# W2's low parts on VectorE, and G split two fields at a time

## The diff under test

VectorE, not GpSimd, makes the low parts of W2, four fields at a time, ahead of its splits of these fields of G. ScalarE's copies and VectorE's subtractions of G take two fields (1024 columns) per instruction; the seventh field of the last round goes alone. The semaphores rise by two. The order of the matmuls and their waits stay.

```diff
@@ gpsimd @@
-            for b, groups in enumerate(GROUPS):
-                cols = len(groups) * M
-                pool.wait_ge(w2h_ready, b + 1)
-                nc.gpsimd.tensor_tensor(w2l[b % 2][:, 0:cols],
-                                        w2[:, groups[0]:groups[-1] + 1, :].rearrange("p f m -> p (f m)"),
-                                        w2h[b % 2][:, 0:cols].bitcast(fp32), ALU.subtract).then_inc(w2l_ready, 1)
@@ scalar @@
             def highs(r, n, first=False, last=False):
-                for i in range(n):
+                for i in range(0, n, 2):
+                    two = min(2, n - i)
                     if i % FG == 0:
...
                     if not first:
-                        act.wait_ge(g_used, r * ROUND + (i + 1 - ROUND))
-                    nc.scalar.copy(gh[i], G[:, bass.ds(r * ROUND + i, 1), :].rearrange("p f b -> p (f b)")
-                                   ).then_inc(gh_ready, 1)
+                        act.wait_ge(g_used, r * ROUND + (i + two - ROUND))
+                    nc.scalar.copy(w1h[:, i * B:(i + two) * B],
+                                   G[:, bass.ds(r * ROUND + i, two), :].rearrange("p f b -> p (f b)")
+                                   ).then_inc(gh_ready, two)
@@ vector @@
             def g_low(r, n, first=False, last=False):
-                for i in range(n):
-                    dve.wait_ge(gh_ready, r * ROUND + (i + 1))
-                    nc.vector.tensor_tensor(gl[i], G[:, bass.ds(r * ROUND + i, 1), :].rearrange("p f b -> p (f b)"),
-                                            gh[i].bitcast(fp32), ALU.subtract).then_inc(gl_ready, 1)
+                for i in range(0, n, 2):
+                    two = min(2, n - i)
+                    if i % FG == 0:
+                        cols = min(FG, n - i) * M
+                        dve.wait_ge(w2h_ready, r * (ROUND // FG) + (i // FG + 1))
+                        nc.vector.tensor_tensor(w2l[i // FG][:, 0:cols], w2[:, bass.ds(r * ROUND + i, cols // M), :]
+                                                .rearrange("p f m -> p (f m)"), w2h[i // FG][:, 0:cols].bitcast(fp32),
+                                                ALU.subtract).then_inc(w2l_ready, 1)
+                    dve.wait_ge(gh_ready, r * ROUND + (i + two))
+                    nc.vector.tensor_tensor(w1l[:, i * B:(i + two) * B],
+                                            G[:, bass.ds(r * ROUND + i, two), :].rearrange("p f b -> p (f b)"),
+                                            w1h[:, i * B:(i + two) * B].bitcast(fp32), ALU.subtract).then_inc(gl_ready, two)
```

## What the kernel has to compute

```python
x0 = xk = e                                   # (512, 39, 16)
for W in (f0, f1, f2):                        # 39*39 or 39*128 rows, 128 columns
    z = einsum('bfd,bgd->bfgd', x0, xk).reshape(b, f * g, d)
    cur = einsum('bpd,pm->bmd', z, W)
    outs.append(cur); xk = cur
z = concatenate(outs, axis=1).sum(-1)         # (512, 384)
h = concatenate([z, dense_ctx], axis=1)
h = maximum(h @ W_top1 + b_top1, 0)
h = maximum(h @ W_top2 + b_top2, 0)
y = h @ W_top3
```

## Where the time went without the edit

| | before |
|---|---|
| median of 3 runs | 669.23 us |
| the profiled execution | 668.1 us, span 666.1 us |
| TensorE matmuls busy | 641.0 us (96%) |
| VectorE busy | 531.3 us (80%) |
| ScalarE busy | 430.1 us (65%) |
| GpSimd busy | 518.0 us (78%) |
| VectorE splits of G, line 718, 39 of them | 33.2 us busy, mean 921 ns |
| TensorE in the chain that ended last | 81% |

### Its profile

How to read it: one execution, slowest core, us unless ns; L and a number is a source line. 1 busy time by engine, 2 the same in 40 slices (tenths; PEclk the granted TensorE clock), 3 DMA queues, 4 the chain that set the end, 5 groups by cost and what they waited for, 6 DMA issues and landing times.

```text
span 666.1 us, 13157 instructions
## 1 busy us (share of the span) xinstructions
PE 641.0 (96%) x2571; PEld 471.4 (71%) x2571; DVE 531.3 (80%) x1691; ACT 430.1 (65%) x1375; POOL 518.0 (78%) x527
## 2 busy tenths in 40 slices
PE   6599999999999999999999899999999999999888
PEld 5466777777777777777777677777777777874663
DVE  2657978888887889798979788788979897975892
ACT  2454677676666767666677666676766667785661
POOL 6768888888888888888888798888888965666330
PEclk8889999999999999999999999999999999998999
DMA  6445404040403122130304040403112030200000
GB/s 196 137 122 189 130 6 139 3 140 2 140 3 120 24 86 57 48 94 21 122 12 131 2 141 2 128 16 88 55 58 85 25 116 6 77 1 0 1 0 0
DMA packets 31648, 45.36 MB, mean 68 GB/s; under 512 B 7081, under 2 KB 14748, under 8 KB 31378
## 3 DMA queue, kind: packets, MB, share of 16 engines
q1 hardware_dynamic: 26002, 43.90, 21.0%
q0 software_dynamic: 5632, 1.31, 2.0%
HBM read 42.65 MB, written 2.52 MB: 68 GB/s over the span
## 4 chain that ended last, share of the span: by engine, by line
PE 81%; POOL 8%; issue 3%; DVE 2%; ACT 2%; DMA 1%; SPq 1%; ACTq 0%; DVEq 0%; POOLq 0%
PE Y L796 20%; PE Y L797 19%; PE Y L798 19%; PE X L742 12%; PE MISC L763 5%; POOL emb L368 5%; DVE w1l L718 2%; PE Y L866 1%; POOL sum L394 1%; PE Y L913 1%; ACT w1h L578 1%; POOL sum L390 1%; PE MISC L752 1%; SPq L308 1%; POOL sum L399 1%
## 5 line engine op out<-in xcount | busy, mean ns | idle before, releaser
L651 DVE SCALAR_TENSOR_TENSOR accd<-Y,x0t,accd 128x128 f32<-128x128 f32 x1216 | 334.9, 342 | 52.7 <-PE Y L798 52.3
L513 ACT ACTIVATE prod<-Y,x0t 128x128 f32<-128x128 f32 x1024 | 290.9, 377 | 60.4 <-PE Y L798 57.6
L796 PE MATMUL Y<-w1h,x1h 128*128 128x512 f32 (+1 forms) x640 | 295.5, 462 | 2.5 <-DVE x1l L687 1.3
L797 PE MATMUL Y<-w1l,x1h 128*128 128x512 f32 (+1 forms) x640 | 247.5, 387 | 0.0
L798 PE MATMUL Y<-w1h,x1l 128*128 128x512 f32 (+1 forms) x640 | 246.8, 386 | 0.0
L368 POOL DMA_INDIRECT emb<-in_tables,rows_now x165 | 165.7, 1004 | 46.5 <-issue 35.4
L796 PEld LDWEIGHTS Y<-w1h,x1h 128*128 128x128 f32 x640 | 120.5, 188 | 48.8 <-DVE accd L651 10.6
L797 PEld LDWEIGHTS Y<-w1l,x1h 128*128 128x128 f32 x640 | 120.8, 189 | 42.7 <-issue 18.3
L798 PEld LDWEIGHTS Y<-w1h,x1l 128*128 128x128 f32 x640 | 120.5, 188 | 24.2
L742 PE MATMUL X<-pairs,w 126*128 126x512 f32 (+1 forms) x224 | 114.0, 594 | 0.4 <-DVE pairs L611 0.4
L483 ACT COPY G<-MISC 128x320 f32 (+1 forms) x64 | 47.5, 742 | 87.1 <-PE MISC L763 86.1
(11 more groups left out here) (103 smaller groups left out, 316.4 us busy)
## 6 DMA issues: line engine op xcount, KB each, us to landing
rot<-x_scratch SPq DMA_DIRECT2D x105, 252.0 KB
spread<-x_scratch SPq DMA_DIRECT2D x15, 252.0 KB
emb<-in_tables,rows_now POOLq DMA_INDIRECT x165, 4.7
w<-in_w SPq DMA_DIRECT2D x1, 2496.0 KB, 12.0
x_scratch<-emb SPq DMA_DIRECT2D x28, 53.6 KB
rot<-x_scratch SPq DMA_DIRECT2D x7, 189.0 KB
x0c<-x_scratch SPq DMA_DIRECT2D x15, 78.0 KB
G<-in_w SPq DMA_DIRECT2D x1, 1024.0 KB, 5.0
```

Of the source, the lines that this page charges most:

```text
L513: done = nc.scalar.activation(prod[:, par, a, i * M:(i + 1) * M], Y[(k * NG + g) % NY][:, i * M:(i + 1) * M], ACT.Copy, scale=x0t[:, k, f: ...
L651: nc.vector.scalar_tensor_tensor(out=acc, in0=src, scalar=x0t[:, k, f:f + 1], in1=other, op0=ALU.mult, op1=ALU.add).then_inc(acc_step, 1)
L796: nc.tensor.matmul(out_y, x1h[:, here], w1h[:, cols], start=True, stop=False)
L797: nc.tensor.matmul(out_y, x1h[:, here], w1l[:, cols], start=False, stop=False)
```

## Timing with the edit

Change in run time: -0.52%.

The changed kernel took 663.91 us, the median of 6 runs (662.48 to 665.49); the kernel before took 668.66 us in 6 runs (667.54 to 669.87). The ratio is 0.9948, with a 95% interval of 0.9929 to 0.9967: faster by 0.5%, or 3.5 us, between 2.2 and 4.7 us. The two medians lie 4.75 us apart, at the upper end of that interval.

The account below looks back on a forecast made before the run. The prediction took VectorE to bound the last weight stage, its rounds falling from 6.85 to 6.2 us. Three rounds save 1.95 us and the last falls from 8.8 to about 7.8: 3 us in sum, 666.2 us, range 664.3 to 668.3.

Parts of the forecast that it names:

- the excess of 0.2 us per split: Last weight stage, before: VectorE's splits of G cost about 0.2 us extra per field, put down to GpSimd's ten subtractions.
- The way to slower: Last weight stage: the excess stays, 49 fields' worth at 0.85 us cost 7 us more, 676 us; slower by over 0.3%: 0.06.
- a round costs VectorE four wide splits and two of W2's: Last weight stage: eight fields cost VectorE 4 x 1.2 + 2 x 0.68 = 6.2 us, against rounds of 6.85 us before.
- the path from a freed half round: Last weight stage: from a freed half round through copies, two splits and two fields of matmuls, about 5.9 us, below 6.2.
- the way to the first matmul: Last weight stage: from a freed half round to its next matmul, grown by a longer copy and split to about 3.2 us.
- Rounds and last round: Last weight stage: three rounds save 3 x 0.65 = 1.95 us; the last falls from 8.8 to about 7.8 us.
- TensorE's round of 24 matmuls: Last weight stage: 24 matmuls at 0.23 us take TensorE 5.6 us a round, below VectorE's 6.2.

## Afterwards

### Why the prediction was right, and where it was off

The forecast was 666.2 us, 3.0 us under before, with 0.75 on faster by over 0.3%. The measured ratio 0.9948 is 3.5 us, with an interval of 2.2 to 4.7, and the stage of the two traces shows 2.9. The measured median, 663.91 us, lies 2.3 us below the forecast and just under the lower end of the range, 664.3. Of that distance 0.6 us is the starting point: the forecast took 3.0 from the first three runs of the kernel before, 669.23 us, and its six runs have a median of 668.66. The two traces show no other stretch that became shorter. The remaining 1.75 us are less than the 3 us over which the six runs of the changed kernel spread: 662.48 us in the one with the highest mean granted clock, 0.990, and 665.49 in the profiled one, at 0.985. What moved the medians apart by more than the stage gained stays open.

The main cause of the gain: GpSimd no longer subtracts in the last weight stage. Before, it held up VectorE's splits (the subtractions that make G's low parts); a split took 0.68 us alone and up to 1.79 beside it. Both engines read two inputs from SBUF there. The Trainium skill (SBUF — State Buffer, Who interferes with whom) says that such instructions contend; the durations fit, but no run moved an input elsewhere. With the subtraction of W2 moved to VectorE, and splits of one field each, the kernel took 661.95 us, ratio 0.9937 (0.9914 to 0.9960), the whole gain. With GpSimd's subtraction in the kernel before cut from 512 to 32 columns, all 39 splits took 680 to 693 ns and the stage fell from 32.29 to 26.57 us. With unused subtractions of the old size put back on GpSimd in the changed kernel, the stage grew from 29.38 to 34.44 us. These two kernels ran once each.

Point by point:

- That the excess of 0.2 us per split was GpSimd's doing: right. The way to slower, that it had another source and 49 fields' worth at 0.85 us would cost 7 us more, fell with the cut to 32 columns and with the subtractions put back.
- That a round costs VectorE four wide splits and two of W2's, 4 x 1.2 + 2 x 0.68 = 6.2 us: too large. It added durations, but back-to-back subtractions overlap by about 0.08 us: from start to start they take 1.14 and 0.60 us, which makes 4 x 1.14 + 2 x 0.60 = 5.76. Ten single ones of 512 columns take 6.02 us, not the 6.8 that adding durations gives, so the move of W2 needed no wide instructions. The wide copies and splits alone, with W2 left on GpSimd, brought nothing that can be told from noise: 667.09 us against 667.25, ratio 0.9997 (0.9979 to 1.0014).
- That VectorE sets the new round at 6.2 us, and the path from a freed half round stays below it with 5.9: wrong, and it is luck that the round, 6.12 us, came out near 6.2. VectorE's work is 5.76 us a round, and what closes the round is that path. Pieces of the changed kernel's chain of waits (start us, us, what; L567 is ScalarE's copy of W2, L571 its wide copy of G, L719 the wide split, L896 to L898 are the matmuls), and VectorE's timeline at the same place:

```profile
620.53 0.02 issue
620.55 0.05 ACTq L567
...
621.17 1.06 ACT w1h L571
...
622.37 1.24 DVE w1l L719
623.60 0.04 issue
623.65 0.50 PE Y L896
...
626.46 0.24 PE Y L898
626.70 0.02 issue
```

```profile
622.37 2.36 DVE L719 TENSOR_TENSOR w1l<-G,w1h 128x1024 fp32r<-128x1024 f32 x2 [0.25 <-ACT w1h L571]
```

  From 620.53, when TensorE frees W2's parts of the half, it takes the copy of W2, the wide copy (1.06 us), the wide split (1.24 us) and the matmuls of all four fields (3.05 us), 6.17 us with the gaps between them, to 626.70, when it is freed again. The forecast had the way to the first matmul right (3.2 us, measured 3.12), but then counted the second split and the matmuls of two fields, where those of four are longer. The wide forms lengthen this path: from the freed half to the end of the first split it is 3.07 us here and 2.20 in the second round of the kernel with single ones, and VectorE waits 0.25 us in it for the wide copy. So they saved VectorE 0.26 us a round (5.76 against 6.02) and gave it back: the stage is 1.0 us longer with them than with single ones (29.38 against 28.35 us, one profile of each; the times can't tell the two apart).
- Rounds and last round: a gain of 1.95 us was forecast for three rounds, 2.21 measured; a length of 7.8 us for the last, 8.15 measured. The two misses nearly cancel, and the sum of 3 us stood at 2.9.
- TensorE's round of 24 matmuls at 0.23 us is 5.5 us, not the 5.6 forecast, and measured 5.41 where nothing held it up; the forecast does not depend on it.

### What to carry to other kernels

Where an instruction takes two or three times as long as its median, look at what the other engines did in that stretch before the engine itself is blamed for its pace: here ten subtractions on an engine off the critical path cost the engine on it more, about 1 us each (39 splits of 921 ns on average against 678 undisturbed are 9.5 us), than the 0.60 us for which it does such a subtraction itself. Add start-to-start distances of back-to-back instructions, not durations. In a ring of buffers, wider instructions help only while the engine's own work closes the ring; once the path through it does, each lengthens the time to the first matmul (here 3.07 against 2.20 us to the end of the first split).

### What the runs showed of the hardware

- The hold-up goes both ways. In the kernel before, GpSimd's subtraction of 512 columns took 1.27 us when VectorE was idle and up to 1.80 beside it (2.22 beside wide splits); VectorE's took 0.68 and up to 1.79. How much VectorE lost depended on what met what: mostly 0.6 us for a wide split, 0.83 for a subtraction of W2 beside the unused subtractions on GpSimd, up to 1.1 for a single split.
- A short one on GpSimd does little: 32 columns took 0.25 us alone and 0.47 to 0.56 among the splits, and the splits stayed at 680 to 693 ns.
- Subtractions of VectorE follow each other every 0.60 us at 512 columns and every 1.14 at 1024, though each lasts 0.68 and 1.22. So two fields in one instruction save 0.06 us, not the 0.14 that durations tell.
- The granted TensorE clock was at its lower level (0.50, which is 1.2 GHz) ahead of the stage in some profiles: from about 609.4 to 612.8 us of the span before and after, and from 615.3 to 618.7 in the kernel with 32 columns on GpSimd. It stayed at 1.00 there with W2 on VectorE and single splits, with the wide forms alone, and with the subtractions put back. TensorE had been busy without a gap over 0.03 us before it fell; why it fell in some and not in others, no run shows. The same two and eight matmuls took 1.44 and 4.99 us before, 1.35 and 5.11 after, and 0.81 and 4.01 where the clock stayed up: about 1.6 us of the span. So the kernels are compared here by the stage itself, where the granted clock was 1.00 in all of them.
